# A decoder layer on one core: row norms, gate sums and key squares moved off VectorE, the value bias added at eviction, the first projection by high parts first, and another order of the work

**Profiler page.** How to read it: one execution, slowest core, us unless ns; L and a number is a source line. 1 busy time by engine, 2 the same in 40 slices (tenths; PEclk the granted TensorE clock), 3 DMA queues, 4 the chain that set the end, 5 groups by cost and what they waited for, 6 DMA issues and landing times.

```text
span 321.0 us, 8045 instructions
## 1 busy us (share of the span) xinstructions
PE 285.4 (89%) x3120; PEld 265.1 (83%) x3120; DVE 259.5 (81%) x544; ACT 197.5 (62%) x385; POOL 198.7 (62%) x174
## 2 busy tenths in 40 slices
PE   0779799299988999999999998999899988999992
PEld 0767688299877998998989987989899978999991
DVE  5773878987977979998899999899866987668563
ACT  4353777379838786676865876887486647434130
POOL 4444564664687875895688969898646857213230
PEclk9985999669959999999999999999999999999998
DMA  5911252133320000000300002200000000100010
GB/s 180 282 34 49 79 153 68 41 125 104 94 67 3 3 3 0 2 3 11 89 2 2 3 3 65 67 0 2 2 1 2 4 2 0 35 0 2 33 36 33
DMA packets 11429, 13.53 MB, mean 42 GB/s; under 512 B 1144, under 2 KB 8952, under 8 KB 11392
## 3 DMA queue, kind: packets, MB, share of 16 engines
q1 hardware_dynamic: 11392, 13.02, 13.2%
HBM read 11.97 MB, written 1.05 MB: 41 GB/s over the span
## 4 chain that ended last, share of the span: by engine, by line
PE 49%; DVE 20%; issue 12%; POOL 10%; ACT 6%; DMA 1%; POOLq 0%; DVEq 0%; ACTq 0%; SPq 0%
PE bank L1148 30%; PE bank_out L1344 7%; DVE a_q L1020 3%; PE bank L1202 3%; DVE queries L987 3%; POOL sq_lo L1101 2%; PE bank L1328 2%; POOL w_a L1061 2%; PE bank L1137 2%; POOL w_kv L1061 2%; PE bank L1218 2%; DVE probsT L917 1%; DVE attn L1005 1%; DVE peak L895 1%; DMA values<-in_wqkvT 1%
## 5 line engine op out<-in xcount | busy, mean ns | idle before, releaser
L1344 PE MATMUL bank_out<-w_xo,attn 128*128 128x256 f32 x384 | 49.5, 284 | 3.2 <-DVE attn L1005 3.2
L1148 PE MATMUL bank<-acts,w_xq 128*128 128x256 f32 x384 | 51.6, 292 | 0.5 <-issue 0.5
L1086 POOL TENSOR_TENSOR scores<-scores,peak 128x512 f32<-128x512 f32 x32 | 34.0, 1062 | 26.8 <-DVE peak L895 23.5
L1344 PEld LDWEIGHTS bank_out<-w_xo,attn 128*128 128x128 f32 x384 | 47.0, 188 | 3.7 <-issue 3.6
L1148 PEld LDWEIGHTS bank<-acts,w_xq 128*128 128x128 f32 x384 | 48.6, 198 | 1.5 <-issue 1.4
L1101 POOL TENSOR_TENSOR sq_lo<-sq,sq_hi 128x512 f16<-128x512 f32 x32 | 39.3, 1244 | 11.5 <-ACT sq_hi L756 11.5
L746 ACT ACTIVATE queries<-bank,cols 128x256 f16<-128x256 f32 x64 | 31.2, 488 | 12.7 <-PE bank L1148 12.7
L1108 POOL TENSOR_TENSOR q_rms<-q_ms,minus_half 128x8 f32<-128x8 f32 x16 | 26.4, 1647 | 13.9 <-DVE q_ms L997 13.9
L987 DVE SCALAR_TENSOR_TENSOR queries<-bank,cols,queries 128x256 f16<-128x256 f32 x64 | 27.3, 475 | 6.1 <-ACT sq L748 6.0
L748 ACT ACTIVATE sq<-bank,cols 128x256 f32<-128x256 f32 x64 | 31.6, 494 | 0.0
L716 ACT ACTIVATE probsT<-bank 128x512 f16<-128x512 f32 x32 | 19.4, 605 | 19.7 <-PE bank L1202 19.7
(11 more groups left out here) (130 smaller groups left out, 688.2 us busy)
## 6 DMA issues: line engine op xcount, KB each, us to landing
stage<-in_Wq SPq DMA_DIRECT2D x4, 512.0 KB, 3.9
stage<-in_Wo SPq DMA_DIRECT2D x4, 512.0 KB, 4.0
resid<-in_x SPq DMA_DIRECT2D x4, 256.0 KB, 4.4
stage<-in_WdownT SPq DMA_DIRECT2D x2, 512.0 KB, 4.3
stage<-in_WupT SPq DMA_DIRECT2D x2, 512.0 KB, 3.6
out<-resid SPq DMA_DIRECT2D x4, 256.0 KB, 2.1
stage<-in_ctxT SPq DMA_DIRECT2D x3, 256.0 KB, 3.0
stage<-in_xT SPq DMA_DIRECT2D x3, 256.0 KB, 2.9
```

Source lines behind the costliest of these rows:

```text
L1086: pool.tensor_tensor(at, at, each_block(peak[:, :]), ALU.subtract).then_inc(s_shifted, 1)
L1148: done = pe.matmul(out_ap, still(a, c), moving(b, c), start=start and c == 0 and i == 0, stop=c == chunks - 1 and i == len(SPLITS) - 1)
L1344: done = pe.matmul(out_bank[:, j * D:(j + 1) * D], attn_x[:, a, h, j * 128:(j + 1) * 128], w_xo_v[:, g, b, h, :], start=g == j == h == i == 0,
```

**Starting point.**

| what | before |
|---|---|
| median of three runs | 319.78 us |
| time of the profiled execution | 322.79 us |
| its span | 321.0 us |
| mean granted TensorE clock | 0.953 |
| TensorE busy (matrix products) | 285.4 us, 89% |
| VectorE busy | 259.5 us, 81% |
| ScalarE busy | 197.5 us, 62% |
| GpSimd busy | 198.7 us, 62% |
| chain that ended last | PE 49%, DVE 20%, issue 12%, POOL 10%, ACT 6% |
| VectorE: sums of the key squares, `k_ms` | 8 x 673 ns and 8 x 421 ns |
| VectorE: `ln_var` of the row norms | 12 x 288 ns |
| TensorE: value projections, bias row of 512 columns | 8 products of `rows` and `pick` |

**Task.**

```python
qkv = einsum('bsd,ed->bse', x, w_qkv) + b_qkv           # 3 x 16 heads of 16
x = layernorm(x + softmax(q @ k.T / 4 + causal) @ v @ w_out.T + b_out)
q = rmsnorm((x @ Wq + bq).heads(16, 128), qn_w)
k = rmsnorm((ctx @ Wk + bk).heads(4, 128), kn_w)        # each for 4 query heads
v = (ctx @ Wv + bv).heads(4, 128)
x = layernorm(x + softmax(q @ k.T / sqrt(128) + mask) @ v @ Wo)
top = argmax(softmax(x @ Wg.T), -1)                     # 2 experts
out0 = gelu(x @ W0a.T + b0a) @ W0b.T + b0b
out1 = relu(x @ W1a.T + b1a) @ W1b.T + b1b
x = layernorm(x + where(top == 0, out0, out1))
```

**Patch.** Seven things change. The row norms: the last step, (x - mean) * rstd, moves from VectorE to ScalarE as one activation with scale rstd and bias -mean * rstd, and GpSimd now makes the variance plus epsilon, the power and that bias. The gate: in place of four fused multiply-and-sum instructions on VectorE for each tile, GpSimd multiplies the rows by the difference of the two gate vectors and ScalarE sums them. The key squares: ScalarE squares each of the four heads with an accumulated sum, in place of one square and a sum on VectorE. The value bias of the cross-attention: a matrix product of one bias row for each of eight context chunks is gone, and the bias is added when the attention's result is read from PSUM. The first projection: queries and keys begin with the high parts, then take the low part of the weights, then the low part of x, then the bias. The buffers of the moments and norm scales are doubled. The order of all steps on all engines is another one, and with it the engine that makes the low part of some loads; the bias rows are split in an ordered step of VectorE and no longer ahead of its list.

```diff
-R_QKV, R_OUT, R_K, R_V, R_DOWN = (0, 0), (1, 512), (1, 0), (2, 0), ((2, 512), (3, 0))
+R_QKV, R_OUT, R_K, R_DOWN = (0, 0), (1, 512), (1, 0), ((2, 512), (3, 0))
...
-    (("x", 0), 3.340, "dve", 7.365),
-    (("qk", 0), 5.619, "pool", 6.751),
-    (("v", 0), 6.930, "pool", 8.861),
-    (("ctx", 0), 8.070, "dve", 9.865),
-    (("wk", 0), 10.777, "dve", 11.909),
-    (("wv", 0), 15.213, "pool", 16.345),
...
+    (("x", 0), 0.300, 3.343, "dve", 4.051),
+    (("qk", 0), 0.780, 5.622, "pool", 6.758),
+    (("v", 0), 2.700, 6.942, "pool", 9.563),
+    (("ctx", 0), 3.180, 8.082, "dve", 9.015),
+    (("wk", 0), 5.100, 10.789, "dve", 12.006),
+    (("wv", 0), 5.580, 13.069, "pool", 14.229),
...
+        def side_of(l, r):
+
+            return attn[:, l, :].rearrange("p (k r q) -> p r k q", r=2, q=S)[:, r]
...
                 elif name == "k_read":
                     job = job_of("k_project", k)
                     wait_filled(act, job)
-                    if k:
-                        act.wait_ge(s_k_sum, k)
-                    act.activation(k_sq[:, :], bank_of(job)[:, :], ACT.Square).then_inc(s_k_read, 1)
+                    if k >= 2:
+                        act.wait_ge(s_k_ms, k - 1)
+                    for g in range(XKV):
+                        head = slice(g * XD, (g + 1) * XD)
+                        act.activation(k_sq[:, head], bank_of(job)[:, head], ACT.Square,
+                                       accum_out=k_ss[:, k % 2, g:g + 1]).then_inc(s_k_read, 1)
                     if k:
...
                     wait_filled(act, job)
                     if parity == 0 and u:
                         act.wait_ge(s_out, u)
-                    act.activation(
-                        attn_x[:, 0, :, :].rearrange("p h (c r q) -> p r c h q", r=2, q=S)[:, parity],
-                        bank_of(job)[:, :].rearrange("p (c h q) -> p c h q", h=GH, q=S), ACT.Copy)\
-                        .then_inc(s_attn_hi, 1)
+                    g = u % XKV
+                    act.wait_ge(s_value_bias, 16)
+                    act.activation(side_of(0, parity), blocks(bank_of(job)[:, :]), ACT.Identity,
+                                   bias=value_bias[:, g:g + 1]).then_inc(s_attn_hi, 1)
+
+                elif name == "norm_end":
+
+                    t, n = k[1], norm_no(k)
+                    act.wait_ge(s_ln_bias, 2 * n + 2)
+                    for j in range(2):
+                        done = act.activation(resid[:, 2 * t + j, :], resid[:, 2 * t + j, :], ACT.Identity,
+                                              bias=ln_bias[:, n % 2, j:j + 1], scale=ln_rstd[:, n % 2, j:j + 1])
+                    done.then_inc(s_normed, 1)
+
+                elif name == "gate":
+                    act.wait_ge(s_gated, k + 1)
+                    for j in range(2):
+                        act.activation(gated[:, j, :], gated[:, j, :], ACT.Copy,
...
-                if name == "constants":
+                if name == "rows":
+                    dve.wait_ge(s_rows_in, 32)
+                    dve.wait_ge(s_cols, 16)
+                    rounded = w_xq[:, 1, 1, 0:RW]
+                    dve.tensor_copy(rounded, raw).then_inc(s_rows, 1)
+                    dve.wait_ge(s_rows, 1)
+                    dve.scalar_tensor_tensor(rows[:, :], rounded.bitcast(f32), cols[:, C_SECOND:C_SECOND + 1], raw,
+                                             ALU.mult, ALU.add).then_inc(s_rows, 1)
+
+                elif name == "constants":
+
                     dve.wait_ge(s_const, 16 * 3)
                     dve.wait_ge(s_cols, 16)
                     dve.tensor_tensor(key_scale[:, :], cols[:, C_QN:C_QN + 1], cols[:, C_KN:C_KN + 1], ALU.mult)\
-                        .then_inc(s_made, 1)
-                    dve.wait_ge(s_made, 5)
-                    dve.tensor_scalar(key_scale[:, :], key_scale[:, :], float(XD) ** -0.5, None, ALU.mult)\
...
-                elif name == "k_read":
-                    dve.wait_ge(s_k_read, k + 1)
-                    if k:
-                        dve.wait_ge(s_k_rms, k)
-                    dve.tensor_reduce(k_ms[:, :], k_sq[:, :].rearrange("p (g n) -> p g n", g=XKV), AX.X,
-                                      ALU.add).then_inc(s_k_sum, 1)
-                    dve.wait_ge(s_k_sum, k + 1)
-                    dve.tensor_scalar(k_ms[:, :], k_ms[:, :], 1.0 / XD, RMS_EPS, ALU.mult, ALU.add)\
-                        .then_inc(s_k_ms, 1)
...
-                        dve.wait_ge(s_normed, n)
+                        dve.wait_ge(s_moments, 2 * n)
                     for j in range(2):
                         dve.bn_stats(stats[:, j, :], resid[:, 2 * t + j, :]).then_inc(s_stats, 1)
                     dve.wait_ge(s_stats, 2 * n + 2)
+                    if n >= 2:
+                        dve.wait_ge(s_ln_bias, 2 * n - 2)
                     for j in range(2):
-                        dve.bn_aggr(moments[:, j, :], stats[:, j, :]).then_inc(s_moments, 1)
-                    dve.wait_ge(s_moments, 2 * n + 2)
-                    dve.tensor_scalar(ln_var[:, :], moments[:, :, 1], LN_EPS, None, ALU.add).then_inc(s_var, 1)
-
-                elif name == "norm_end":
-                    t = k[1]
-                    dve.wait_ge(s_rstd, norm_no(k) + 1)
-                    for j in range(2):
-                        done = dve.tensor_scalar(resid[:, 2 * t + j, :], resid[:, 2 * t + j, :],
-                                                 moments[:, j, 0:1], ln_rstd[:, j:j + 1],
-                                                 ALU.subtract, ALU.mult)
-                    done.then_inc(s_normed, 1)
+                        dve.bn_aggr(moments[:, n % 2, j, :], stats[:, j, :]).then_inc(s_moments, 1)
 
                 elif name == "norm_turn":
-                    wait_high = TURNS.index(k) + 1
-                    dve.wait_ge(s_acts_hi, wait_high)
...
                 elif name == "x_values_read":
                     u, parity = k
                     dve.wait_ge(s_attn_hi, 2 * u + parity + 1)
-                    at = lambda l: attn_x[:, l, :, :].rearrange(
-                        "p h (c r q) -> p r c h q", r=2, q=S)[:, parity]
-                    dve.tensor_tensor(
-                        at(1), bank_of(job_of("x_values", u, parity))[:, :].rearrange(
-                            "p (c h q) -> p c h q", h=GH, q=S),
-                        at(0).bitcast(f32), ALU.subtract).then_inc(freed["dve"], 1)
+                    g = u % XKV
+                    dve.wait_ge(s_value_bias, 16)
+                    dve.scalar_tensor_tensor(side_of(1, parity), blocks(bank_of(job_of("x_values", u, parity))[:, :]),
+                                             value_bias[:, g:g + 1], side_of(0, parity).bitcast(f32),
+                                             ALU.add, ALU.subtract).then_inc(freed["dve"], 1)
 
                 elif name == "x_add":
                     dve.wait_ge(s_out, XKV * (k + 1))
                     dve.wait_ge(s_normed, norm_no((0, k)) + 1)
                     dve.tensor_tensor(resid_of(k), out_bank[:, :], resid_of(k), ALU.add).then_inc(s_added, 1)
-
-                elif name == "gate":
-                    dve.wait_ge(s_gate, 16)
-                    dve.wait_ge(s_normed, norm_no((1, k)) + 1)
-                    for j in range(2):
-                        for e in range(2):
-                            dve.tensor_tensor_reduce(gate_junk[:, :], resid[:, 2 * k + j, :], gate_sb[:, e, :],
-                                                     1.0, 0.0, ALU.mult, ALU.add, logits[:, k, j, e:e + 1])\
-                                .then_inc(s_logits, 1)
-                            dve.wait_ge(s_logits, 4 * k + 2 * j + e + 1)
-
-                    dve.tensor_tensor(routed[:, k, :, 0], logits[:, k, :, 0], logits[:, k, :, 1], ALU.is_ge)\
-                        .then_inc(s_route0, 1)
-                    dve.wait_ge(s_route0, k + 1)
-                    dve.tensor_scalar(routed[:, k, :, 1], routed[:, k, :, 0], -1.0, 1.0, ALU.mult, ALU.add)\
...
                 elif name == "k_read":
+                    pool.wait_ge(s_k_read, XKV * (k + 1))
+                    if k:
+                        pool.wait_ge(s_k_rms, k)
+                    pool.tensor_scalar(k_ms[:, :], k_ss[:, k % 2, :], XD * RMS_EPS, None, ALU.add)\
+                        .then_inc(s_k_ms, 1)
...
                 elif name == "norm":
-                    pool.wait_ge(s_var, norm_no(k) + 1)
-                    pool.tensor_tensor(ln_rstd[:, :], ln_var[:, :], minus_half[:, 0:2], ALU.pow)\
+                    n = norm_no(k)
+                    pool.wait_ge(s_moments, 2 * n + 2)
+                    if n:
+                        pool.wait_ge(s_rstd, n)
+                    pool.tensor_scalar(ln_var[:, :], moments[:, n % 2, :, 1], LN_EPS, None, ALU.add)\
+                        .then_inc(s_var, 1)
+                    pool.wait_ge(s_var, n + 1)
+                    if n >= 2:
+                        pool.wait_ge(s_normed, n - 1)
```

(143 more changed lines are left out.)

258 lines of the change are left out of this document (116 added, 142 removed).

**After the run.** The edit saved 5.4% of the run time.

The changed kernel took 304.02 us, the median of four runs (302.1 to 306.56), beside 321.52 us for the kernel before (319.1 to 323.66). The ratio is 0.946, with a 95% interval of 0.935 to 0.957. The 319.78 us named at the start was the median of the first three of these four executions of the kernel before. The profiled execution of the changed kernel took 306.56 us. Some executions of a kernel ran over 1.5% slower than its fastest, at a lower granted clock, and the ratios here are taken over the others alone.

What follows compares the result with a forecast made beforehand. TensorE was taken to bound most of the kernel, VectorE and GpSimd the early filling. Gains of 4, 2, about 3 and about 2 us, less about 1, made about 10 us off 319.8: 310 us, range 302 to 318.

Steps and rivals of the forecast that it cites:

- start 2: First product, which had waited 10.4 us for the low part of x, begins earlier on the high parts: 2 us gained.
- bias rows 4: Value projection: dropping eight bias rows, half of 16 products of 512 columns (8.4 us), saves about 4 us, nearly all TensorE's path.
- the hole at 60 us: TensorE's 5.8 us wait ending with a VectorE step: relieving VectorE, which sets the pace before 100 us, shortens it about 3 us.
- clock 2: TensorE's clock, at 0.50 to 0.65 from 20 to 30 us and 0.50 from 60 to 65: smaller holes return about 2 us.
- tail minus 1: End of the kernel: the last row norm, with more and longer steps on GpSimd and ScalarE, costs about 1 us.
- After 120 us, where TensorE is full, work taken from VectorE buys almost nothing.: From 120 to 180 us TensorE is busy 59.52 of 60 us; there only products it no longer does count.
- The way to the other side: Longer GpSimd chains and new holes with half clock give back early gains: about 322 us; within 2% had chance 0.25.

**Why the prediction was right, and where its steps were wrong.**

The forecast was 310 us in a range of 302 to 318, faster by over 2% with a chance of 0.70. The measured time is 304.0 us, beside 321.5 us before. The direction and the range held. The sum under them gave 10 us (start 2, bias rows 4, the hole at 60 us 3, clock 2, tail minus 1) where 17.5 us were measured, and it had no term for the new order, which came in only as a danger. That it came near is in part luck: it priced the relief of VectorE by itself, and by itself, in the old order, that relief made the kernel slower.

**The main cause.** The gain needs two things together: the steps that left VectorE, and an order of all lists made for their new places. With the new operations in the old order the kernel took 327.2 us, 6 us more than before. With the new order and the last steps of the norms, the gate sums and the key sums put back on VectorE it took 320.4 us, as much as before. With both it takes 304.0 us. In the new order it is in the main VectorE's time as such that counts: with the moved steps left where they are, and 31.8 us of idle instructions added on VectorE, the time was 326.0 us, while GpSimd's busy time rose by only 2.3 us. With the row norms alone back (VectorE busy for 242.2 us in place of 226.0) it was 310.2 us. TensorE's idle time between its first and last product fell from 18.9 to 10.8 us.

**"After 120 us, where TensorE is full, work taken from VectorE buys almost nothing."** Too strong, though most of the gain did come early. The one stretch from 120 to 180 us, in which TensorE was busy for 59.52 of 60 us, was taken for all that followed. From 120 us to its last product TensorE idled for 6.5 us before and 2.2 us after, so 4.3 of the 17.3 us by which that stretch became shorter were holes; the other 13.0 us were work already done by 120 us or dropped. With the idle instructions on VectorE, TensorE stood still for 1.2 to 2.1 us at a time at 91, 144, 204, 234, 255 and 276 us. A TensorE that is 97% busy still waits at the ends of chains that pass VectorE.

**"VectorE sets the pace of the hole at 60 us, so its relief shortens it by 3 us."** TensorE idled there for 5.8 us, from 58 to 64 us, while VectorE was busy for 4.97 of the 5 us after 60. The hole went, but not by the relief. With VectorE relieved and the old order kept, it was 6.0 us long. Of the moved steps only the variance (0.17 us) had stood ahead of the awaited keys in this hole; the key sums and the norm's last step came behind them. With the new order and the moved steps back on VectorE, TensorE no longer waited for those keys at all, so the order closed it. A full engine in a hole may be full of work that could have come later. VectorE's busy time fell by 33.5 us in all, not by some 40.

**"The eight bias rows of the value projection give 4 us on TensorE's own path."** TensorE's group of bias rows shrank from 8.4 to 3.6 us, as forecast, but the time didn't follow: with the bias rows back and a plain eviction (the step that reads the result out of PSUM) the kernel took 303.3 us. Adding the bias made each eviction longer (701 against 610 ns on ScalarE, 744 against 683 ns on VectorE, 32 times each). This term of the sum was not there within the spread of the runs, 4 us; why is not shown.

**"The first product begins earlier, 2 us."** It began at 6.75 us in place of 10.4. With the old first projection back, two executions took 305.64 and 306.65 us, 2 us above the changed kernel by their mean, but the two profiled executions were equal (306.65 and 306.56 us). So 2 us is neither borne out nor refuted.

**"The clock gives back about 2 us, the tail costs 1."** Around the early holes the granted clock stood at 0.50 to 0.65 before, and in the same stretches at 1.00 after. But new slow stretches came behind other holes (0.60 and 0.72 from 50 to 60 us, 0.51 from 85 to 90 us), so the mean up to 120 us rose only from 0.89 to 0.94. At the two levels 0.50 and 1.00 that is, by these means, about 26 us at the lower one before and 14 after. A product of 256 columns (`acts`, `w_xq`) took 439 ns from 91 to 94 us of the kernel before, at 0.50, and 286 ns from 120 to 180 us, at 1.00. So 12 us less at the lower level give back at most about 4 us, an estimate from these rows. TensorE's busy time, 5.6 us lower, can't be split into clock and bias rows: the same 3,112 products took 279.8 us in the changed kernel and 285.4 us in the old order. A clock term of 2 us is thus possible, and not measured. The tail term was right: from the last product to the end, 6.3 us became 7.3, with the variance (0.23 us), the power (0.71), two bias steps (0.50) and two activations (1.09) in a row.

**The way to the other side** was named as longer chains through GpSimd and new holes in a new order, with 322 us. The longer chains are real, but they cost most in the old order: there, the moved steps cost 6 us. TensorE waited for `resid` from ScalarE three times (1.9 us) and for `scores` from GpSimd four times (3.5 us).

**What stays open.** In the run with the old order the moved steps stood where VectorE's had stood, and in the run with the parts put back they stood at ScalarE's places. Neither order was fitted to its operations, so the two runs show that the pieces depend on each other, and not what the best order for each set would give. Which of the positions matter was not taken apart.

**What to carry to other kernels.**

Where each engine works through a fixed list, moving steps to a freer engine and ordering the lists are one change: try them together, and try each alone before you say which one pays. To learn what an engine's time is worth, add idle instructions to it that nobody waits for; here 1 us of VectorE's time cost 0.7 us of the whole (22 of 31.8), at a busy share of only 74%. Before you count on a relief in a hole, look whether the steps that go stand ahead of the one that is waited for. Before work is taken off TensorE, price what it adds at the eviction: here 3.7 us less of bias rows on TensorE came with 4.9 us more of evictions on ScalarE and VectorE, and no gain could be measured.

**What the runs showed of the hardware.**

A step on VectorE whose operands all lie in SBUF can take far longer with a GpSimd step beside it, and the other way round. The two lists of durations below (min, median and max in ns, first and last start) are those of the norms' last step, on VectorE before and on ScalarE after:

```profile
L967 DVE TENSOR_SCALAR resid<-resid,moments,ln_rstd x24: 397/411/1376, 64.6 to 318.0; 128x256 f32<-128x256 f32 x24
```

```profile
L795 ACT ACTIVATE resid<-resid,ln_bias,ln_rstd x24: 584/596/615, 51.8 to 301.6; 128x256 f32<-128x256 f32 x24
```

ScalarE is slower in the median (596 against 411 ns) but steady, and its mean (596 ns) is below VectorE's (637 ns), whose worst case was 1,376 ns. The plainest case is the low part of the first x, in the timeline of the kernel before and then of the changed one:

```profile
6.65 2.92 POOL L1061 TENSOR_TENSOR w_a<-values,w_a 128x1024 fp32r<-128x1024 f32 x1 [4.04 <-ACT w_a L656]
...
7.30 2.83 DVE L824 TENSOR_TENSOR acts<-values,acts 128x512 fp32r<-128x512 f32 x1
```

```profile
4.86 0.69 DVE L859 TENSOR_TENSOR acts<-values,acts 128x512 fp32r<-128x512 f32 x1 [2.40 <-ACT acts L674]
...
6.69 2.37 POOL L1059 TENSOR_TENSOR w_a<-values,w_a 128x1024 fp32r<-128x1024 f32 x1 [4.08 <-ACT w_a L674]
```

Beside GpSimd's split the instruction took 2.83 us and ended 0.56 us after it. Placed ahead of the split it took 0.69 us, and the split itself 2.37 in place of 2.92 us. In the run with the old order GpSimd was the one that lost, with 2.12 us for a step that takes 1.04 alone, beside a weight split of VectorE. The Trainium skill, in SBUF — State Buffer, section "SBUF: two separate sides", says that VectorE and GpSimd share one pair of ports and that it is "an exclusive lock, not a bandwidth split": the one that starts first holds it for its whole instruction. On VectorE's side it names instructions in a two-port mode, and those with two inputs in SBUF against a GpSimd step that reads SBUF; TensorE and ScalarE never wait there. By that rule the traces agree in this: the low parts have two inputs in SBUF, the loser ends shortly after the winner (0.56 us after it in the kernel before, 0.90 us in the run with the old order), and the same step on ScalarE keeps to 584 to 615 ns. That the first to start wins shows in the kernel before (6.65 against 7.30 us) and not in the run with the old order, where GpSimd lost with a recorded start 0.01 us ahead of VectorE's. Whether the norms' last step, with one input tensor, runs in such a mode on VectorE, no row shows. How much of the 16 us comes from this and not from VectorE's own work, no run here tells apart.
